# Decay exponents of a chunked state-space mixer: a running sum on VectorE over rows fetched from DRAM, in place of two products on TensorE

## What was changed

The decay exponents no longer come from TensorE. TensorE turns dA of a half (four transposes), ScalarE copies it out of PSUM, and SP stores it in DRAM as rows. For each pair of slots four transfers fetch the rows back, each repeated over 32 partitions, and VectorE runs one scan of 512 elements over them, in which a factor of 0 restarts the sum and masks the earlier positions. ScalarE takes the exponential from SBUF. The products with the triangular matrix and GpSimd's two products are gone. The scores of a pair stand behind the gating product in VectorE's order. The step sizes of both halves are made in group 0: those of the first half in slot 0 (turned in slot 1), those of the second in slots 3 to 6; the first group's pair 0 is made in slot 1 in place of slot 0.

```diff
-        dah, dal = (mx(n, [P, HT, 2 * SLOTS], F32R) for n in ("dah", "dal"))
         dtg = mx("dtg", [P, HT, 2 * SLOTS])
-        m1h, m1l = (mx(n, [P, HT, PH, L], F32R) for n in ("m1h", "m1l"))
+        da_rows = mx("da_rows", [P, PH, HT * L])
+        after = mx("after", [P, PH * HT, L])
+        fall = mx("fall", [P, PH * HT * L])
...
+        row_store = nc.dram_tensor("row_store", (2 * GROUPS * PAIRS, PH, NB, HT * L), F32).ap()
...
+                def store_rows(h):
+                    sp.wait_ge(dat_done, h + 1)
+                    sp.dma_start(row_store[h * GROUPS * PAIRS:(h + 1) * GROUPS * PAIRS].rearrange(
+                        "a e q m -> (a e) (q m)"), dat[:, :]).then_inc(dat_out, 16)
+
+                def load_rows(pair):
+                    wait(sp, fall_done, g * PAIRS + pair)
+                    for q in range(NB):
+                        sp.dma_start(da_rows[q * L:(q + 1) * L, :, :],
+                                     row_store[g * PAIRS + pair, :, q, :].unsqueeze(0).broadcast_to([L, PH, HT * L])
+                                     ).then_inc(rows_in, 16)
+
+                def spread_scores(pair):
+                    sp.wait_ge(sco_done, g * PAIRS + pair + 1)
+                    wait(sp, y_done, g * SLOTS + 2 * pair)
+                    for q in range(NB):
+                        at = slice(q * L, (q + 1) * L)
+                        sp.dma_start(bd[at, q, :], sco[at, :]).then_inc(bd_in, 16)
+
...
                 for s in range(SLOTS):
                     n = g * SLOTS + s
+                    if s % 2 == 0 and not (is_at(g, 0) and s == 0):
+                        if is_at(g, GROUPS) and s == 0:
+                            sp.wait_ge(dat_out, 32)
+                        load_rows(s // 2)
...
-                    if s % 2 == 0:
-
-                        sp.wait_ge(sco_done, g * PAIRS + s // 2 + 1)
-                        wait(sp, y_done, n)
-                        for q in range(NB):
-                            rows = slice(q * L, (q + 1) * L)
-                            sp.dma_start(bd[rows, q, :], sco[rows, :]).then_inc(bd_in, 16)
+                    if is_at(g, 0) and s == 1:
+                        store_rows(0)
+                        sp.wait_ge(dat_out, 16)
+                        load_rows(0)
+                        spread_scores(0)
+                    if is_at(g, 0) and s == SLOTS - 1:
+                        store_rows(1)
+                    if s % 2 == 0 and not (is_at(g, 0) and s == 0):
+                        spread_scores(s // 2)
...
-                def output_sums(s):
-
-                    pool.wait_ge(grp_done, 2 * (g + 1))
-                    if s == 0 and is_at(g, 0):
-                        pool.wait_ge(const_dve, 1)
-                    wait(pool, d_done, g * PAIRS + s // 2)
-                    for m1, c in ((m1h, dah), (m1l, dal)):
-                        nc.gpsimd.tensor_tensor(
-                            m1[:, :, :, :], c[:, :, HEADS * s:HEADS * s + PH].bitcast(F32).unsqueeze(3)
-                            .broadcast_to([P, HT, PH, L]),
-                            since[:, :].unsqueeze(1).unsqueeze(1).broadcast_to([P, HT, PH, L]),
-                            ALU.mult).then_inc(m1_done, 1)
-
 
...
-                        pe.wait_ge(exp_done, g * PAIRS + (s - 1) // 2 + 1 if s else g * PAIRS)
+                        if first and s == 1:
+                            pe.wait_ge(dtz_done, 1)
+                        if first and s == 2:
+                            pe.wait_ge(dat_done, 1)
+                        if first and s == 4:
+                            pe.wait_ge(dtz_done, 3)
+                        if first and s == SLOTS - 1:
+                            pe.wait_ge(dat_done, 2)
...
-                    def decay_sums():
-                        pr = g * PAIRS + s // 2
-                        pe.wait_ge(m1_done, 2 * (pr + 1))
-                        wait(pe, xt_done, n)
-                        dst = pT[:, :].rearrange("p (j e i) -> p j e i", j=HT, e=PH)
-
-                        pe.matmul(dst, after_r[:, :], m1h[:, :, :, :], start=True, stop=False)
-                        pe.matmul(dst, after_r[:, :], m1l[:, :, :, :], start=False, stop=True).then_inc(d_done, 1)
+                    def turn_dt(h):
+                        pe.wait_ge(dts_done, h + 1)
+                        pe.wait_ge(xt_done, n)
+                        for j in range(HT):
+                            mm = pe.transpose(pT[:, j * P:(j + 1) * P], dt_work(h)[0][:, j * H:(j + 1) * H],
+                                              ident[:, :])
+                        mm.then_inc(da_turned, 1)
...
-                        if new_half:
-                            wait(pe, xt_done, n)
-                            dt_projection(half)
+                        if first:
+                            dt_projection(0)
...
-                            if new_half:
-                                pe.wait_ge(const_done, 2)
-                                pe.wait_ge(const_dve, 1)
-                                score_products()
-                            decay_sums()
-                            if not new_half:
-                                score_products()
+                            if first:
+                                pe.wait_ge(const_done, 1)
+                            score_products()
                     else:
                         if own:
                             x_projection()
                             turn_x()
                             gate_projection()
-                            if s % 2 == 0:
-                                decay_sums()
+                            if first and s == 1:
+                                turn_dt(0)
+                            if first and s == 3:
+                                pe.wait_ge(xl_done, PIECES)
+                                pe.wait_ge(xt_done, n)
+                                dt_projection(1)
+                            if first and s == 6:
+                                turn_dt(1)
...
-                    if own and s % 2 == 0:
-                        act.wait_ge(d_done, g * PAIRS + s // 2 + 1)
-                        nc.scalar.activation(dec[:, :, :, :].rearrange("p j e i -> p (j e i)"),
-                                             pT[:, :], ACT.Exp).then_inc(exp_done, 1)
+                    def decays(pair):
+                        act.wait_ge(fall_done, g * PAIRS + pair + 1)
+                        nc.scalar.activation(dec[:, :, :, :], fall[:, :].rearrange("p (e j i) -> p j e i", e=PH, j=HT),
+                                             ACT.Exp).then_inc(exp_done, 1)
+
+                    def take_turned_dt(h):
+                        act.wait_ge(da_turned, h + 1)
+                        wait(act, dat_out, 16 * h)
+                        nc.scalar.copy(dat[:, :].rearrange("p (q j i) -> p q j i", q=NB, j=HT),
+                                       pT[:, :].rearrange("p (j q i) -> p q j i", j=HT, q=NB)).then_inc(dat_done, 1)
+
+                    if own and s % 2 == 0 and not (first and s == 0):
+                        decays(s // 2)
+                    if first and s == 1:
+                        take_turned_dt(0)
+                        decays(0)
+                    if first and s == 4:
+                        dt_exp(1)
+                        dt_log(1)
+                    if first and s == 6:
+                        take_turned_dt(1)
...
                     def group_columns():
-                        wait(dve, d_done, g * PAIRS)
                         heads = bass.ds((g - half * GROUPS) * 2 * SLOTS, 2 * SLOTS)
-                        nc.vector.tensor_copy(dtg[:, :, :], dts[:, :, heads])
-                        nc.vector.tensor_copy(dah[:, :, :], th_(dta)[:, :, heads]).then_inc(grp_done, 1)
-                        dve.wait_ge(grp_done, 2 * g + 1)
-                        low_part(dal[:, :, :], th_(dta)[:, :, heads], dah[:, :, :]).then_inc(grp_done, 1)
-
-                    def scores():
+                        nc.vector.tensor_copy(dtg[:, :, :], dts[:, half, :, heads])
+
+                    def sum_falls(pair):
+                        dve.wait_ge(rows_in, 16 * NB * (g * PAIRS + pair + 1))
+                        wait(dve, exp_done, g * PAIRS + pair)
+                        nc.vector.tensor_tensor_scan(fall[:, :], da_rows[:, :, :].rearrange("p e m -> p (e m)"),
+                                                     after[:, :, :].rearrange("p m i -> p (m i)"), 0.0,
+                                                     ALU.add, ALU.mult).then_inc(fall_done, 1)
+
+                    def scores(s):
...
                     if s == 0:
-                        if not new_half:
+                        if not first:
                             group_columns()
                         for i in range(2):
                             dve.wait_ge(bc_tap, 2 * g + 1 + i)
```

(105 more changed lines are left out.)

## The program it belongs to

```python
# b = 1024 tokens in 32 chunks of 32, H = 128 heads of 64, 8 groups of 16 heads, state size 128
dt = clip(softplus(dt + dt_bias), 0)          # step sizes, dt from a projection
dA = dt * A                                   # A = -exp(A_log)
cum = cumsum(dA within a chunk)
Ldec = exp(cum[i] - cum[j]) for i >= j, else 0
scores = einsum(C_i, B_j) * Ldec * dt_j
y = einsum(scores, x) + D * x                 # then gate, group norm, output projection
```

## The kernel as it stood

| | |
|---|---|
| median of 3 runs | 1867.03 us (1866.83 to 1868.23) |
| the profiled execution | 1867.67 us, its span 1865.9 us |
| mean granted TensorE clock | 0.987 of full speed |
| PE busy / DVE / ACT / POOL | 96% / 69% / 59% / 38% of the span |
| chain of waits that ended last | PE 70%, issue 16%, POOL 7%, DVE 4%, ACT 2% |
| DMA | 155.14 MB, mean 83 GB/s |
| L429 POOL m1h<-dah,since (both parts), x64 | 74.8 us busy under this name, mean 1169 ns |
| L446 POOL wl_<-wraw,wh, x256 | 374.8 us busy, mean 1484 ns |
| ps_T<-m1h and ps_T<-m1l (L609, L610), x64 each | median 392 and 393 ns |
| one 128x512 score product on DVE (L1297, L1303) | 0.69 us |
| step sizes of a half on DVE (L1208 to L1217) | from 889.01 to 897.64 us in the second half |

### Its profile

One profiled execution on the slowest core, in us unless ns is written; L12 is line 12 of the kernel. 1 busy time (PEld: TensorE's weight loads), 2 busy tenths in 40 slices (PEclk: granted clock), 3 DMA queues, 4 the chain that ended last, 5 costly groups with the idle time before them and its releaser, 6 DMA issues.

```text
span 1865.9 us, 31383 instructions
## 1 busy us (share of the span) xinstructions
PE 1787.3 (96%) x11192; PEld 1403.5 (75%) x11192; DVE 1289.3 (69%) x1723; ACT 1095.8 (59%) x1611; POOL 705.8 (38%) x550
## 2 busy tenths in 40 slices
PE   6897999999999999999899999999999999889998
PEld 3445787777787777778677777777878787668887
DVE  6897576767676766765777666666666676657774
ACT  6864756665756566665576666666666666532111
POOL 0002544444545444453355444445444545300000
PEclk9998999999999999999899999999999999999999
DMA  7303322232323222222133222222232323230000
GB/s 177 84 23 120 96 91 83 88 100 71 101 84 101 73 96 90 79 90 79 56 109 126 97 75 94 90 79 90 79 95 74 113 63 109 84 99 26 11 11 18
DMA packets 63087, 155.14 MB, mean 83 GB/s; under 512 B 11024, under 2 KB 11280, under 8 KB 62784
## 3 DMA queue, kind: packets, MB, share of 16 engines
q1 hardware_dynamic: 62464, 152.41, 26.5%
q0 software_dynamic: 576, 2.10, 0.3%
HBM read 135.59 MB, written 2.10 MB: 74 GB/s over the span
## 4 chain that ended last, share of the span: by engine, by line
PE 70%; issue 16%; POOL 7%; DVE 4%; ACT 2%; DMA 0%; POOLq 0%; SPq 0%; ACTq 0%; DVEq 0%
PE ps_X L494 6%; PE ps_O L494 6%; PE ps_O L495 6%; PE ps_O L496 6%; PE ps_X L496 5%; PE ps_X L495 5%; PE ps_G L494 5%; PE ps_G L496 5%; PE ps_G L495 5%; PE ps_Y L598 5%; POOL wl_ L446 3%; PE ps_T L583 2%; POOL m1h L429 1%; PE ps_O L525 1%; PE ps_G L639 1%
## 5 line engine op out<-in xcount | busy, mean ns | idle before, releaser
L446 POOL TENSOR_TENSOR wl_<-wraw,wh 128x512 fp32r<-128x512 f32 x256 | 374.8, 1484 | 159.7 <-ACT wh L817 159.7
L458 POOL TENSOR_TENSOR gacc<-gacc,gsq 128x512 f32<-128x512 f32 x112 | 148.0, 1321 | 502.9 <-ACT gsq L980 502.9
L1227 DVE SCALAR_TENSOR_TENSOR xc<-ps_X,wo,xc 128x496 f32<-128x496 f32 (+2 forms) x384 | 275.3, 717 | 70.7 <-ACT xc L948 61.2
L977 ACT ACTIVATE gh<-gg 128x512 fp32r<-128x512 f32 x128 | 80.8, 631 | 302.1 <-DVE gg L1247 302.1
L494 PE MATMUL ps_X<-xh,wh 128*128 128x512 f32 x512 | 215.8, 421 | 10.0 <-POOL wl_ L446 6.4
L494 PE MATMUL ps_G<-xh,wh 128*128 128x512 f32 x512 | 210.7, 411 | 0.4 <-DVE xc L1227 0.4
L494 PE MATMUL ps_O<-woh,gh 128*128 128x512 f32 x512 | 201.6, 394 | 3.1 <-DVE acc L1270 2.9
L496 PE MATMUL ps_X<-xh,wl_ 128*128 128x512 f32 x512 | 203.5, 397 | 0.0
L495 PE MATMUL ps_X<-xl,wh 128*128 128x512 f32 x512 | 202.6, 396 | 0.0
L496 PE MATMUL ps_G<-xh,wl_ 128*128 128x512 f32 x512 | 200.7, 392 | 0.0
L495 PE MATMUL ps_O<-wol,gh 128*128 128x512 f32 x512 | 200.0, 391 | 0.0
(11 more groups left out here) (293 smaller groups left out, 3780.8 us busy)
## 6 DMA issues: line engine op xcount, KB each, us to landing
wraw<-in_w_raw SPq DMA_DIRECT2D x130, 512.0 KB, 3.4
wo<-in_w_out SPq DMA_DIRECT2D x130, 259.5 KB, 3.5
bd<-sco SPq DMA_DIRECT2D x256, 64.0 KB, 2.0
wbc<-in_w_bc SPq DMA_DIRECT2D x17, 517.0 KB, 4.8
xr<-in_x_cols SPq DMA_DIRECT2D x32, 256.0 KB, 6.4
stage<-in_w SPq DMA_DIRECT2D x4, 896.0 KB, 5.0
stage<-in_w2t SPq DMA_DIRECT2D x4, 896.0 KB, 4.5
acc<-in_x_cols SPq DMA_DIRECT2D x8, 256.0 KB, 2.8
```

Source lines behind the costliest of these rows:

```text
L446: nc.gpsimd.tensor_tensor(wl_[:, b1, cols], wraw[:, b1, cols], wh[:, b1, cols].bitcast(F32), ALU.subtract).then_inc(wl_done, 1)
L458: nc.gpsimd.tensor_tensor(gacc[:, :], gacc[:, :], src, ALU.add).then_inc(gacc_done, 1)
L1227: ins = nc.vector.scalar_tensor_tensor(out=d[:, :, k:], in0=src[:, :, :L - k], scalar=w[:, CK - 1 - k:CK - k], in1=d[:, :, k:], op0=ALU.mu ...
```

## Timing with the edit

New time over old: 0.9965, so close to no change.

The changed kernel takes 1861.65 us (median of 8 executions, 1859.69 to 1862.44) against 1867.74 us (8 executions, 1866.13 to 1869.84): a ratio of 0.9965, 95% interval 0.9956 to 0.9975. It is faster by 6 us, where 22 us were forecast. The profiled execution has a span of 1858.8 us after 1865.9 us.

A forecast was written before the change was run, and what follows sets the result against it. The prediction took TensorE to set the mixer's pace, busy 198.77 of 200 us. It summed 1867 - 29 (products) - 11 (second half's start) + 13 (first pair's decays) + 5 (crowding) = 1845 us, between 1836 and 1857 us.

The forecast's parts named there:

- 64 pairs of products at 0.46 us: Mixer, even slots: each removed pair holds TensorE 0.46 us, all on the path, so 29 us gained.
- elsewhere the scan fits: Outside group 0: the scan, estimated at 1.2 us, fits on VectorE, which works 136 of 200 us; no cost booked.
- strongest rival: VectorE's scan, exponential and scores delay next slot's convolution taps, 0.7 us per pair, 45 us, ending at 1890; slower: chance 0.05.
- Every removed product was on the path: Mixer: TensorE sets the pace, so whatever leaves its order shortens the run unless another engine comes too late; 29 us.
- GpSimd's lighter load: Mixer: GpSimd's products fall away too, but the windows leave next to no wait for them to explain; no gain booked.
- The start of the second half: TensorE's 8.7 us stand for the decays and 7 us of low clock after it both go: about 11 us gained.
- the first pair's decays: Group 0: a chain of 13 us from about 181 brings y near 195, after 182.3: 13 us lost.
- VectorE's crowding by the second half's step sizes: Group 0, slots 4 and 5: 8.6 us of moved VectorE work holds TensorE another 5 us.
- The first wait of 8.9 us: Group 0: TensorE's first wait, 8.9 us, was to go.

## Looking back

### Why the prediction was wrong

The forecast was 1845 us, 22 us faster; 6 us came (1861.65 after 1867.74).

**The main cause: the place of the scan in slot 0.** The forecast counted 64 pairs of products at 0.46 us as 29 us on the path and said that outside group 0 the scan fits on VectorE, as that engine works 136 of 200 us. The first part came out in sum, the second failed. A steady group fell from 89.54 to 88.63 us, 0.9 in place of 1.84 us. In slot 0 the scan stands behind the masking of the B-C products, for which VectorE waits idle for 2.55 us, and the exponential, the scores and the low part of the gated y queue behind it; TensorE's output products in slot 1 then stand idle 0.68 us. With nothing but the scan moved ahead of that idle time the kernel took 1847.4 us, 14.3 us less, and a group 87.68 us, 1.86 less than before the change. A busy share could not show this; the engine had room, but not between these two instructions. The step that failed is "elsewhere the scan fits", booked at nothing; it cost 0.95 us in each of 15 groups. The forecast had named a neighbour of it as its strongest rival, the scan, the exponential and the scores in a row delaying the next convolution taps at 0.7 us for each of 64 pairs. The row of instructions did delay TensorE, but through the low part of the gated y, and in one pair of four.

**Every removed product was on the path: right in sum by luck, not in each slot.** In slot 2 of each group TensorE came 0.46 us earlier and waited that much longer for the output banks, which wait for GpSimd's inverse root and VectorE's scale-and-add (idle 0.66 us, before 0.19). With the scan ahead and the root taken earlier on GpSimd, the kernel took 1833.8 us and a group 86.77 us. What slot 2 did not give came from elsewhere: the forecast waved GpSimd's lighter load away, but before the change TensorE stood idle 0.43 us at the start of slot 4 in each group for the low parts of the weights, behind GpSimd's decay products, and that wait went. The 1.86 us a group with the scan ahead are thus three pairs of products (1.38 us) and about 0.5 us of that wait, and not four pairs.

**The start of the second half: right.** About 11 us were forecast. Groups 7 and 8 took 196.81 us and now take 176.98: 19.8 us, of which 5.3 us are a projection of 48 small products (0.11 us apart) that only moved into group 0 and was booked on neither side, and 1.8 the steady gain. Leaving those out, 12.7 us remain for the stall of 8.7 us, one of 0.8 us and the low clock behind the first, which is 1.00 now after 0.66 of full speed.

**Group 0: the direction was right, the size too small.** Forecast were 13 us for the first pair's decays and 5 us for VectorE's crowding by the second half's step sizes, less the products of its own slots: 16 us. It became 28.7 us longer. The first wait of 8.9 us was to go; it stayed, as one of 8.24 us, now for the convolution behind the step sizes. y of slot 1 came at 195.4 us, after 182.3 before the change and as estimated (195); the chain to it took 14.9 us from its transposes at 180.5 us on, where 13 us from 181 were estimated. What was left out is what follows such a stall: at a granted clock of 0.64 (window from 195 to 203 us) y took 1.98 us where it had taken 1.09, and the next x projection was slow too, so that the next slot's tap came 15.5 us later than before and not 13. When the first pair's rows were taken from an input that lay ready in DRAM, without the store and the fetch behind it, the kernel took 1856.8 us, 4.9 us less, and the wait for y fell from 14.27 to 8.95 us. The rest of that wait is by the timeline the scan, the exponential, the two products and the spreading, for which TensorE waits; no run puts them back into the slot before, so what their new place costs by itself is not shown. The crowding is 7.2 us and not 5: so much faster was the kernel without the second half's step-size arithmetic. TensorE stood 4.99 and 0.96 us for the low part of y there, which VectorE made behind that arithmetic, the first time behind a reciprocal of 3.35 us. And 5.3 us are the moved projection.

**The fetches from DRAM: no cost in the steady state, as forecast.** With the rows fetched only once and used for every scan the kernel took 1860.9 us, within 1 us of the changed kernel.

The sum of the misses: 12.1 us in 13 steady groups (0.93 each) and 12.5 in group 0, less 5.1 at the change of halves (the moved projection adds 5.3 to the one and takes 5.3 from the other) and 4.2 in front of the first slot and behind the start of the last, which are within the scatter of single executions. That makes 15.3 us. The spans of the two profiled executions lie 7.1 us apart where 22 were forecast, a miss of 14.9 us; the median misses the forecast by 16.7 us.

### What to carry to other kernels

When work moves from the engine that sets the pace to one with spare time, look for the spare time at the exact place in its order: ask what the new instruction stands behind and what stands behind it, and put it ahead of the next idle wait. Count a removed instruction as gained only where the wait behind it isn't set by something else; here one in four was not gained at first, and it took a reordering on a third engine to free it. Work that moves to another stage is booked twice, out and in, with the low clock after any stall that it makes.

### What the runs showed of the hardware

- The scan of 128x512 fp32 elements takes 1.22 us when VectorE is undisturbed, 1.8 times the 0.69 us of a product of two such tensors. The Trainium skill says of the built-in scan that it "runs at half throughput" (DVE: opcode table, instruction layouts, handler registers and perf-mode slots, Datapath and trigger behaviour); the trace agrees in direction, with 1.8 times the duration and not twice.
- The same scan takes up to 2.31 us when GpSimd works on the weights, as in VectorE's and GpSimd's timelines of the changed kernel:

```profile
206.06 2.31 DVE L1331 TENSOR_TENSOR_SCAN fall<-da_rows,after 128x512 f32<-128x512 f32 x1
```
```profile
204.29 2.99 POOL L461 TENSOR_TENSOR wl_<-wraw,wh 128x512 fp32r<-128x512 f32 x2 [3.13 <-ACT wh L839]
```

This scan starts at 206.06 and ends at 208.37; GpSimd's two subtractions run from 204.29 to 207.28, and 1.09 us remain from there to the scan's end, nearly its undisturbed length. With the first pair's rows ready it was the same: GpSimd ended at 183.18, the scan at 184.26 us. The Trainium skill describes an exclusive lock on the ports that both share, held for the whole instruction, against a VectorE operation with two SBUF inputs (SBUF — State Buffer, SBUF: two separate sides); the rows agree.
- A short stall of TensorE costs more than the idle time in the brackets. Matmuls start 0.23 us apart and are drawn 0.39 us long, so the idle time is counted from an end that a successor would have overlapped: 0.68 us idle stretched the way to the output products by 0.83 us, and removing the wait shortened the group by 0.95 us.
- In the last 8 us of the stall of 14.3 us the granted clock was 0.50 of full speed, the level of 1.2 GHz. In the 8 us from its end on (195 to 203 us) it was 0.64, a mixture of the levels of 2.4 and 1.2 GHz; from 203 us on it was at full speed again.
